# Deformable attention with factored interpolation weights, a re-ordered pipeline and a normalisation of four tiles at once

**Profiler page.** One profiled execution on the slowest core, in us unless ns is written; L12 is line 12 of the kernel. 1 busy time (PEld: TensorE's weight loads), 2 busy tenths in 40 slices (PEclk: granted clock), 3 DMA queues, 4 the chain that ended last, 5 costly groups with the idle time before them and its releaser, 6 DMA issues.

```text
span 2797.3 us, 48486 instructions
## 1 busy us (share of the span) xinstructions
PE 1992.2 (71%) x15712; PEld 1410.9 (50%) x15712; DVE 1518.3 (54%) x3547; ACT 753.3 (27%) x1194; POOL 1131.5 (40%) x2004
## 2 busy tenths in 40 slices
PE   4999998607228887579568777776889577776193
PEld 3888885207217674358333333322555466663193
DVE  6666663301457774434875555554666677773111
ACT  1222222203013332112145544531222222221041
POOL 0444443072535553502405666650111455552524
PEclk9999999858657776899767777776999666665596
DMA  4000000025450000216334555411000000000263
GB/s 168 1 0 0 0 0 1 2 83 146 61 33 1 0 0 0 100 42 197 127 141 185 202 203 198 193 78 31 1 0 0 0 0 0 0 0 1 73 205 106
DMA packets 80523, 180.23 MB, mean 64 GB/s; under 512 B 18352, under 2 KB 61488, under 8 KB 75568
## 3 DMA queue, kind: packets, MB, share of 16 engines
q1 hardware_dynamic: 62880, 124.27, 12.1%
q0 software_dynamic: 17408, 53.84, 8.0%
q10 hardware_dynamic: 144, 0.92, 0.1%
HBM read 155.67 MB, written 23.33 MB: 64 GB/s over the span
## 4 chain that ended last, share of the span: by engine, by line
PE 37%; issue 23%; POOL 19%; DVE 16%; DMA 2%; ACT 1%; POOLq 1%; DVEq 1%; ACTq 0%; SPq 0%
PE ps L645 4%; PE ps L1643 4%; POOL shift_sb L290 4%; PE ps L1610 3%; PE ps L1623 2%; PE ps L407 2%; PE ps L446 2%; POOL slots_x L1816 2%; POOL xn_sb L1248 2%; POOL rstd_sb L293 2%; PE ps L453 2%; DVE rs_sb L836 2%; PE ps L1056 2%; DVE rs_sb L816 2%; PE ps L1345 2%
## 5 line engine op out<-in xcount | busy, mean ns | idle before, releaser
L290 POOL TENSOR_SCALAR shift_sb<-rstd_sb,newt_sb 128x1 f32<-128x1 f32 x384 | 164.6, 429 | 250.5 <-DVE rstd_sb L281 197.5
L645 PE MATMUL ps<-arena 128*128 128x32 f32 x1024 | 169.3, 328 | 108.5 <-DVE x_sb L698 106.8
L353 PE MATMUL ps<-const_sb,xns_sb 128*128 128x128 f32 x256 | 82.8, 396 | 224.1 <-POOLq L1854 175.8
L645 PEld LDWEIGHTS ps<-arena 128*128 128x128 f32 x1024 | 161.6, 248 | 122.1 <-DVE x_sb L698 103.4
L1056 PE MATMUL ps<-slab,arena 128*32 128x320 f32 x2048 | 207.9, 577 | 1.5 <-issue 1.5
L1130 ACT ACTIVATE slab<-slab,const_sb 128x2560 f32<-128x2560 f32 x64 | 154.7, 2422 | 106.8 <-DMA slab<-pos_d 106.8
L353 PEld LDWEIGHTS ps<-const_sb,xns_sb 128*128 128x128 f32 x256 | 50.4, 215 | 248.4 <-issue 128.0
L1805 POOL DMA_INDIRECT slab<-in_experts,wrow_sb x48 | 47.0, 978 | 281.3 <-PE ps L1643 118.7
L358 ACT ACTIVATE xt_sb<-ps 128x128 f32 (+3 forms) x160 | 54.6, 341 | 380.8 <-PE ps L353 380.8
L1929 PEld LDWEIGHTS ps<-slab,arena 128*128 128x128 f32 (+1 forms) x832 | 105.2, 192 | 78.5 <-DVE arena L2019 45.2
L1600 PE MATMUL ps<-const_sb,arena 128*128 128x128 f32 x128 | 25.4, 285 | 163.5 <-DMA arena<-slots_x 102.3
(11 more groups left out here) (254 smaller groups left out, 4914.9 us busy)
## 6 DMA issues: line engine op xcount, KB each, us to landing
slab<-pos_d SPq DMA_DIRECT2D x32, 2560.0 KB, 8.7
slab<-in_experts POOLq DMA_DIRECT2D x16, 578.0 KB, 4.4
arena<-slots_x SPq DMA_DIRECT2D x64, 128.0 KB, 4.5
slots_y<-slab SPq DMA_DIRECT2D x64, 128.0 KB, 2.8
slots_x<-zeros_sb SPq DMA_DIRECT2D x1, 3072.0 KB, 28.2
slab<-in_wa SPq DMA_DIRECT2D x1, 2048.0 KB, 14.5
ctx_sb<-in_ctx_t SPq DMA_DIRECT2D x1, 2048.0 KB, 19.7
xn_sb<-in_mask SPq DMA_DIRECT2D x1, 2048.0 KB, 11.1
```

The lines of the kernel that those rows point to most:

```text
L290: pool.tensor_scalar(a, y, y, v, ALU.mult, ALU.mult).then_inc(sem["newton_steps"], 2)
L353: i = pe.transpose(out_ps[:, u * P:(u + 1) * P], xns_sb[:, u * D:(u + 1) * D], ident)
L645: i = pe.matmul(OB[:, c * 32:(c + 1) * 32], pt[:, c * P:(c + 1) * P], vm[old_p][:, c * 32:(c + 1) * 32], start=True, stop=True)
```

**Old kernel.**

| | before |
|---|---|
| time, median of 3 runs | 2797.84 us (2797.25 to 2799.09) |
| the profiled execution's own time | 2799.31 us |
| its span in the trace | 2797.3 us |
| TensorE matmul busy | 1992.2 us (71%) |
| VectorE busy | 1518.3 us (54%) |
| GpSimd busy | 1131.5 us (40%) |
| ScalarE busy | 753.3 us (27%) |
| chain that ended last, by engine | TensorE 37%, issue 23%, GpSimd 19%, VectorE 16%, DMA 2% |

**Reference program.**

```python
K, V, Qp = k @ Wk.T + bk, v @ Wv.T + bv, q @ Wq.T + bq        # q = layernorm(x); k = v = context
off = Qp @ Woff.T + boff                                      # (b, q, 16 heads x 5)
loc_x = mod(ref + off + loc, sign_lens)                       # ref = -3 .. 1
ix = ((loc_x / (key_len - 1) * 2.0 - 1.0 + 1.0) * key_len - 1.0) / 2.0
x0 = floor(ix); dx = ix - x0
sk = 0.5 * ((1 - dx) * K[x0] + dx * K[x0 + 1])                # zero outside the sequence; sv likewise from V
attn = softmax(einsum('bhqd,bhqkd->bhqk', Qh / sqrt(8), sk))
ctx = einsum('bhqk,bhqkd->bhqd', attn, sv)
x = x + tanh(g) * (ctx @ Wo.T + bo)
```

**Change tried.** A tile's weight max(0, 1 - |p - j|) is no longer formed. The places are clamped; keys and values are multiplied by a 64 x 64 matrix per sequence (`knots`, a product on TensorE between two ScalarE copies), so that the gather multiplies by plain |p - j|, and what the clamp cut off returns as a factor per place (`fac`, worked out by two ScalarE instructions per group, stored to HBM and loaded per tile), which multiplies the scores on VectorE and the weights on GpSimd. VectorE's `hats` pass is gone. The engines' programs are written out tile by tile in a new order, values are gathered ahead of keys, `vals` has three buffers, and the normalisation's GpSimd part runs once for four tiles, its transposes and the copy too.

```diff
+knots = 0.5 * (abs(a - b) == 1) - (a == b) * np.where((a == 0) | (a == S - 1), 0.5 - 0.5 / (S - 1), 1.0)
+knots[0, S - 1] = knots[S - 1, 0] = 0.5 / (S - 1)
...
 # place_dve (per group of four tiles)
-            dve.tensor_tensor(part(posn[g % 2]), a, b, ALU.add).then_inc(sem["positions_ready"], 1)
+            link(dve.tensor_tensor(a, a, b, ALU.add))
+            dve.tensor_scalar(part(posn[g % 2]), a, FIRST_PLACE, LAST_PLACE, ALU.max, ALU.min).then_inc(
+                sem["positions_ready"], 1)
+            dve.tensor_tensor(part(excess[g % 2]), a, part(posn[g % 2]), ALU.subtract).then_inc(
+                sem["position_steps"], 1)
+        def place_factors(act, g):
+            act.wait_ge(sem["position_steps"], 8 * (g + 1))
+            e = excess[g % 2][0:NSAMP]
+            act.activation(e, e, ACT.Abs, scale=PLACE_SCALE).then_inc(sem["factors_ready"], 1)
+            act.wait_ge(sem["factors_ready"], 2 * g + 1)
+            act.activation(e, e, ACT.Relu, scale=-1.0, bias=const("ones")[0:NSAMP, 0:1]).then_inc(
+                sem["factors_ready"], 1)
+        def load_factors(queue, t, k):
+            for half in range(2):
+                queue.dma_start(fac[k][32 * half:32 * half + 16, :],
+                                fac_d[bass.ds(t * 2, 2), half * (NSAMP // 2):(half + 1) * (NSAMP // 2)].rearrange(
+                                    "b (h k) q -> h b (k q)", k=NK)).then_inc(sem[f"hats_loaded_{k}"], 16)
 # place_sync
+            sp.wait_ge(sem["keys_zeroed"], 2)
+            for t in range(3):
+                load_factors(sp, t, t)
...
+            for t in range(3, NT):
                 sp.wait_ge(sem["keys_gathered"], t - 2)
-                load_keys(sp, t, k)
-                load_hats(sp, t, k)
+                load_keys(sp, t, t % 3)
+                load_hats(sp, t, t % 3)
+                sp.wait_ge(sem["weights_ready"], t - 2)
+                load_factors(sp, t, t % 3)
 # a2_pe
+            def to_knots(t):
+                pe.wait_ge(sem["ks_ready"], t + 1 + past(2, "ks_ready"))
+                pe.matmul(KV[:, 0:256], lane("knots"), kvs, start=True, stop=True).then_inc(sem["k_projected"], 1)
 # order of a step u: gather values(u), keys_values(u+1), gather keys(u), output(u-2), to_knots(u+1),
 # sum of scores(u), spread of weights(u-1), transposes of four tiles (every fourth step)
 # a2_act
+                if u + 1 < NT:
+                    distance(u + 1, 0)
+                # exp(u-1), keep_keys(u+1), copy of values(u)
+                if u + 1 < NT:
+                    distance(u + 1, 1)
+                    widen_keys(u + 1)
 # a2_dve
-                dve.tensor_scalar(half_of(hat[k], half), half_of(hat[k], half), 1.0, 1.0, ALU.min,
-                                  ALU.subtract).then_inc(sem["hats_ready"], 1)
+                    dve.tensor_tensor(e, SAMPLED, fac[t % 3], ALU.mult).then_inc(sem["scores_ready"], 1)
-                    ln_dve(dve, ln_number_attn(2, u - 2), u - 2, 1)
+                if 0 <= u - 3 < NT and (u - 3) % GT == GT - 1:
+                    g = (u - 3) // GT
+                    ln_dve(dve, ln_number_attn(2, g), g * GT, GT, after=updates_attn(2, u - 3))
+            dve.wait_ge(sem["positions_stored"], 32 * NG)
+            dve.memset(arena[0:64, after_places:after_places + 3 * ARR], 0.0).then_inc(sem["keys_zeroed"], 1)
 # a2_pool
-                    ln_pool(pool, ln_number_attn(2, u - 2), u - 2, 1)
+                    pool.tensor_tensor(e2[t % 2], e2[t % 2], fac[t % 3], ALU.mult).then_inc(sem["weights_ready"], 1)
+                if u >= 7 and (u - 7) % GT == 0 and (u - 7) // GT < NG:
+                    newton_pool(pool, ln_number_attn(2, (u - 7) // GT), GT)
+                if u >= 8 and (u - 8) % GT == 0 and (u - 8) // GT < NG:
+                    g = (u - 8) // GT
+                    normalise_pool(pool, ln_number_attn(2, g), g * GT, GT)
```

More of the change, by code:

```diff
@@ L72 @@
 HATS = NSAMP * S
-LANES, NLANES = layout(("spread", 4 * P), ("o2", 4 * D), ("summing", 32), ("widening", P))
+LANES, NLANES = layout(("spread", 4 * P), ("o2", 4 * D), ("summing", 32), ("widening", P), ("knots", P))
 SLAB0 = max(NWF0, NWF2 + HATS, NWY1, NWY3)
@@ L215, in flamingo @@
         lanes_sb = cut(NLANES)
-        keys_sb = [cut(P), cut(P), xn_sb[:, 3776:3904]]
+        keys_sb = [cut(P), xn_sb[:, 3776:3904], xn_sb[:, 3904:4032]]
+        excess = [xn_sb[:, 0:512], xn_sb[:, 512:1024]]
+        ARR = NK * S
+        after_places = NT * P + 2048 + GW
+        fac = [arena[0:64, after_places + ARR * k:after_places + ARR * (k + 1)] for k in range(3)]
+        kvs = arena[:, after_places + 1024:after_places + 1280]
         used[0] = 0
@@ L235, in flamingo @@
         hat = [slab1[:, 0:HATS], slab1[:, HATS:2 * HATS], slab0[:, NWF2:NWF2 + HATS]]
-        vals = [xn_sb[:, 640 * k:640 * k + 640] for k in range(2)]
+        vals = [xn_sb[:, 0:640], xn_sb[:, 640:1280], arena[:, after_places + 1536:after_places + 2176]]
         prod2, wvals = xn_sb[:, 1280:1920], xn_sb[:, 1920:2560]
@@ L251, in x_tiles, with ln_dve @@
             return x_sb[:, bass.ds(t * D, w * D)]
-        def ln_dve(dve, n, t, w, first=False, own=False):
+        def ln_dve(dve, n, t, w, first=False, own=False, after=None):
             if isinstance(n, int) and n == 0:
@@ L284, in ln_pool, with newton_pool @@
         def ln_pool(pool, n, t, w, keep=None):
+            newton_pool(pool, n, w)
+            normalise_pool(pool, n, t, w, keep)
+        def newton_pool(pool, n, w):
             pool.wait_ge(sem["ln_guessed"], n + 1)
@@ L305, in ln_pool, with normalise_pool @@
                 pool.wait_ge(sem["newton_steps"], 12 * n + 4 * k + 4)
+        def normalise_pool(pool, n, t, w, keep=None):
+            y = rstd_sb[:, 0:w]
+            pool.wait_ge(sem["newton_steps"], 12 * n + 12)
             pool.wait_ge(sem["xn_turned"], n)
@@ L344, in ln_all_dve, with updates_attn, updates_ffn @@
             i.then_inc(sem["rows_normalised"], 1)
-        def updates(n):
-            return n - NG + 1
+        def updates_attn(layer, t):
+            return (NT + NG) * layer + t + 1
+        def updates_ffn(layer, g):
+            return (NT + NG) * layer + NT + g + 1
         def ln_pe(pe, n, out_ps, w):
@@ L354, in ln_pe, with ln_act, ln_number_attn @@
             i.then_inc(sem["xn_turned"], 1)
-        def ln_act(act, n, out_ps, t, w):
+        def ln_act(act, n, out_ps, t, w, group=True):
             act.wait_ge(sem["xn_turned"], n + 1)
             act.activation(xt_sb[:, bass.ds(t * P, w * P)], out_ps[:, 0:w * P], ACT.Copy).then_inc(
-                sem["xt_group_ready" if w == GT else "xt_tile_ready"], w)
-        def ln_number_attn(layer, t):
-            return NG + (NT + NG) * layer + t
+                sem["xt_group_ready" if w == GT and group else "xt_tile_ready"], w)
+        LN_WIDTH = {0: 1, 1: 1, 2: GT, 3: 1}
+        def ln_number_attn(layer, i):
+            return NG + sum(NT // LN_WIDTH[l] + NG for l in range(layer)) + i
         def ln_number_ffn(layer, g):
-            return NG + (NT + NG) * layer + NT + g
+            return ln_number_attn(layer, NT // LN_WIDTH[layer]) + g
         def steps(eng, lag, step, ahead=0):
@@ L992, in place_sync @@
             for g in range(NG):
[L993 to L997, removed]
+                for dst, src, ready, n in ((pos_d, posn, "positions_ready", g + 1),
+                                           (fac_d, excess, "factors_ready", 2 * g + 2)):
+                    sp.wait_ge(sem[ready], n)
+                    sp.dma_start(dst[g * BT2:(g + 1) * BT2].rearrange("n s q -> s n q"),
+                                 src[g % 2][0:NSAMP].rearrange("s (n q) -> s n q", q=S)).then_inc(
+                        sem["positions_stored"], 16)
+                sp.wait_ge(sem["positions_stored"], 32 * (g + 1))
                 if g == 0:
@@ L1036, in half_of, with ln_turn2, gather, keys_values @@
+                load_hats(sp, t, t % 3)
+                sp.wait_ge(sem["weights_ready"], t - 2)
+                load_factors(sp, t, t % 3)
         def half_of(a, half):
             return a[:, half * (HATS // 2):(half + 1) * (HATS // 2)]
+        LAST2 = NT + 8
+        def ln_turn2(u):
+            return (u - 9) // GT if u >= 9 and (u - 9) % GT == 0 and (u - 9) // GT < NG else None
         def a2_pe(pe):
-            def keys_values(t, first=False):
-                if positive(t):
+            def gather(u, kind):
+                for s in range(2):
+                    for hl in range(2):
+                        for a in range(4):
+                            h = 8 * s + 2 * a + hl
+                            at = (kind * H + h) * 32
+                            i = pe.matmul(GATHERED[2 * kind + s][32 * a:32 * a + 32, :], kvw[u % 2][:, at:at + 32],
+                                          hat[u % 3][:, h * NK * S:(h + 1) * NK * S], start=hl == 0, stop=hl == 1)
+                return i
+            def keys_values(t):
+                if t:
@@ L1049, in keys_values, with step @@
```

(185 more changed lines are left out.)

129 lines of the change are left out of this document (50 added, 79 removed).

**Effect.** Faster: a run takes 3.4% less time than it did.

The changed kernel takes 2702.45 us (median of 4 runs, 2698.91 to 2708.09), 0.9661 of the time before (2797.55 us, median of 4 runs; 95% interval 0.9641 to 0.9681), 95.1 us less. The profiled execution took 2699.34 us, with a span of 2697.5 us.

A forecast was written before the change was run, and what follows sets the result against it. The prediction took a tile-to-tile loop through GpSimd's normalisation and additions to bind the third attention, no engine being full. 32 x (13.9 - 9.8) = 131 us saved, 21 given back: 2798 - 110 = 2688, say 2690 us, range 2640 to 2745.

The forecast's parts named there:

- a loop from one tile's new x to the next: Third attention: projection, new x, normalisation on GpSimd, three additions, next projection bind at 13.9 us a tile; about 5 us left.
- the forecast's other reason: Third attention: normalisation leaves the tile-to-tile loop, done for four tiles at once, some steps later; no separate size given.
- The time of a tile: Third attention's 32 tiles: 9.8 us each instead of 13.9, saving 131 us.
- Its largest term: TensorE's work a tile: 10.8 us plus some 0.7 for a knots product, near 11.5 us, less at a higher clock.
- ScalarE's order: ScalarE's sequence a tile, value gather, key projection, copies, second distance, widening, next gather: 8 to 10 us.
- the way to a slower kernel: Factors wait for weights three tiles back and gate distances: a 15 us loop a tile, about 2855 us; chance of slower 0.05.
- What is given back: Third attention: more position work on VectorE, a second store and a later first gather cost 21 us.

**Why the prediction came out, and where its steps were off.**

The forecast was 2690 us, 110 us less; 2702.45 us were measured, 95.1 us less, within its range.

**The main cause: a loop through GpSimd, stretched by VectorE's pass over the hats.** The forecast read the old stage as a loop from one tile's new x to the next, swollen where GpSimd's instructions ran beside that pass (the minimum that turns distances into weights). The old kernel's timeline has the two side by side (start, us, engine, line):

```profile
1509.18 2.14 POOL L1248 TENSOR_TENSOR xn_sb<-xn_sb 128x128 f32<-128x128 f32 x1
1509.54 1.47 DVE L1179 TENSOR_SCALAR slab<-slab 128x2560 f32<-128x2560 f32 x1
```

The runs bear it out: with the pass alone left out of the old kernel the time fell by 71 us, to 2725.7 us, and GpSimd's addition fell from 2.13 to 0.45 us. The forecast left open whether GpSimd's standing still or VectorE's own 3 us a tile was the price. Two runs decide it: with a reduction of 1350 columns to one, 1.54 us, in the pass's place GpSimd ran freely and the time was 2729.4 us; with a two-input minimum of 1350 columns, 1.55 us, GpSimd stood still as before and the time was 2796.7 us. The Trainium skill, "SBUF — State Buffer", section "Who interferes with whom", states that a VectorE instruction in a two-port mode, or with two SBUF inputs beside a GpSimd instruction that reads SBUF, contends with GpSimd, and that one with a single SBUF input outside those modes does not. The three forms here agree (2.13, 2.20 and 0.45 us for one addition), if the pass, which has one input, runs in such a mode; that is our reading of its speed, 2560 columns in 1.48 us where the two-input form did 1350 in 1.55. No run kept the pass in the new order of the programs, so what it would cost there is not shown.

**The normalisation of four tiles at once.** Taking it out of the loop was the forecast's other reason, and in the new pipeline it matters: with each tile's normalisation put back ahead of the next tile's additions, the changed kernel took 2840.8 us, 138 us more and above the old one. What it cost in the old order no run shows.

**The time of a tile.** 9.8 us were forecast and 9.50 measured, 126 us saved where 131 were expected (which counted 32 periods from 13.9 us, and 13.59 was the mean). That they are so close is partly luck, for the time is not set as the forecast had it. Its largest term was TensorE, 11.5 us at the old clock (11.6 by the period of 13.9 us that it used) and "less if a fuller engine gets a higher one", without a size. Over the stage the clock rose from 0.74 to 0.95 as the idle time went, and in the pairs of tiles that no wait holds up TensorE is busy 9.00 of 9.00 us at 1.00 and a tile takes 8.45 us. ScalarE's order, put at 8 to 10 us, binds only as a part of a longer loop.

Two things add to 8.45 us. The statistics of four tiles stand ahead of the products, so TensorE waits 1.7 to 2.5 us once in four tiles and then runs a half gather in 3.6 to 4.5 us instead of 2.36; moved behind the products, the clock stayed at 1.00. The other is a loop through the factors: GpSimd's weights of one tile release the loading of the factors three tiles on, ScalarE's distance waits for these, and the next tile's exponential, which its weights need, stands behind that distance. The forecast named this wait as the way to a slower kernel, at 15 us a tile. The loop exists, but is 9.0 to 9.1 us long; it has 48% of the chain that ended last in the stage, TensorE's gathers 14%. It showed alone once the statistics had been moved (9.15 us a tile, 2695.8 us), and opened when the factors got a semaphore of their own as well (8.83 us, 2676.8 us). So the forecast had the wait and missed its path, from one tile to the next through ScalarE's program, and with it its size.

**What is given back.** 21 us were forecast, 27.7 measured: 4.3 us of later position work, 18.7 us from there to the first gather, and 4.7 us behind the last tile, where the normalisation of the last four tiles must run out and which the forecast had not counted. Without that last term it is 23.0 us. The 4.3 us are not firm: in three other kernels with the same position work its last instruction began 2.8 to 7.0 us later still. Of the 18.7 us, 8.8 us pass from the issue of the first factors to their landing; they stand behind 2560 KB of places on the same queue, which we take for the reason, though no run moved them. Two distances (2 x 2.43 us) follow. With the factors off the distances' semaphore the way from the last position instruction to the first gather took 11.7 us instead of 22.6.

**What to carry to other kernels.**

When a small GpSimd instruction takes several times its neighbours' time, look at which form VectorE runs beside it before counting VectorE's busy time: here a one-input minimum over 2560 columns and a two-input one over 1350 held it up, and a reduction as long as these did not. After a loop is cut, size the next ones in the new order, piece by piece: what stands behind what in each program closes loops that the data doesn't. And a load that one late instruction needs should not be counted on the semaphore that an early one waits for.

**What the runs showed that was not expected.**

GpSimd's stretched addition had begun first: in the old kernel it starts at 1509.18 us and VectorE's pass at 1509.54 us, and it still ended 0.3 us behind the pass, at 1511.32 us. All 20 additions from 1480 to 1742 us do so, with starts 0.24 to 0.36 us ahead of the pass; the profile's spans on GpSimd are rough, so when it first touched its data is not shown.

TensorE's clock followed small gaps. With a wait of 2.0 us the stretch behind it had a mean granted clock of 0.72, between the levels of 1.2 and 2.4 GHz, and its first half gather took 4.50 us. With the statistics moved behind the products those waits were gone, and from 1480 to 1740 us the clock was 1.00, the upper level, with 2.36 us for a half gather. The clock also rose, from 0.74 to between 0.83 and 0.85, in the old kernel when only a VectorE pass was taken out.
